# Chunk 0's recurrence started inside the mixture of chunk 1, on eight cores

## The chip, the cores and the metric

The kernel runs on all eight cores of one Trainium2 chip. Each core takes 16 of the 128 batches (32 tokens each, so 512 tokens) and never speaks to another core. The metric is device time in microseconds of the slowest core. Five engines work side by side, each through its own queue in order: TensorE (matmuls and transposes), VectorE, ScalarE (activations and copies), GpSimd and SyncE (DMAs). They meet only at semaphores. A matmul in 32-bit floats shows as several instructions in the trace.

## The reference, cut to what matters

Two transformer-like layers on a tensor `x` of 128 batches, 32 tokens, 128 channels, all in 32-bit floats:

```python
x = x + attention0(adapter0(x, cond))            # softmax attention, 16 heads
x = x + experts0(modulated0(x, cond))            # 8 experts, top 2, and a shared one: "mixture 0/1"
x = x + recurrence(head_mixing(x, cond))         # below
x = x + experts1(generated_linear(x, cond))      # 8 experts, top 2: "mixture 2/3"
```

`head_mixing` computes, for each token, a 16 by 16 softmax over its own heads. The recurrence is a linear attention with a solve at each token, for 16 heads of 8 channels:

```python
h_kk = exp(log_f) * h_kk + beta * k k^T          # 8 x 8 per head
h_kv = exp(log_f) * h_kv + beta * k v^T
o    = solve(h_kk + diag(lamb), q) @ h_kv        # conjugate gradients in the reference
out  = rms_norm(o * sigmoid(gate)) @ Wo
```

## The kernel before, in words

The 512 tokens are four tiles of 128. After the attention phase they are worked as two **chunks** of 256 tokens (two tiles each), and there are four **mixtures**: 0 and 1 are the first expert layer of chunk 0 and chunk 1, 2 and 3 the second. A mixture is a row of **units**, half an expert each: units 0 to 17, 18 to 35, 36 to 51 and 52 to 67. In a unit TensorE multiplies the input by two weight blocks (`unit_up`, L907 and L908), ScalarE takes the Silu of one half, VectorE multiplies the halves (`unit_mul`, L1624), TensorE multiplies that product by the output weights two units later (`unit_down`, L923), and after every second unit ScalarE scales the sum by the router's weight (`expert_scale`) and GpSimd adds it (`expert_add`, L1561). Three PSUM banks (0 to 2) form the ring of the up products, banks 3 and 7 take the down products; an up pair waits for the product three units back in that ring.

The recurrence is not run token by token. For each chunk:

- the head mixing: `k_x2T`, `k_kx`, `k_scores`, `k_max`, `k_sub`, `k_exp`, `k_sum`, `k_probs`, `k_weighted`, `k_oT`, `k_y`. It is a chain that goes back and forth between TensorE, VectorE and ScalarE.
- the projection `m_project`, gates, and the norms of q and k by Newton steps on VectorE (`m_norm_step`), which are short instructions each waiting for the one before;
- the forget factors: `m_own_forgets` (GpSimd), `m_forgets` (TensorE), `m_span` (a scan on VectorE, L1883), `m_blocks` (ScalarE, four copies into a block-diagonal matrix). The blocks lie in the memory of the first layer's up weights `w13`, the spans in that of `w2`, so mixture 1 must be past those weights;
- the states: `m_added` (VectorE, L1868) makes the outer products, `m_states` (TensorE, L1112) multiplies each head's block by them, all tokens at once, and `m_keep` (ScalarE) evicts. There are four **pieces** of eight heads, each in two PSUM banks (0 and 1, or 2 and 3);
- the solve: `m_diagonal`, then `m_elimination` (VectorE, a generator of 32 steps; pivots L1901, columns L1907, products L1929, differences L1937), `m_rhs`, back-substitution `m_back` and `m_out_of_above`, `m_outputs` (L1984), the sum on TensorE (`m_summed`, L1126) and `m_gate`;
- the ending: norm by roots (`s_norm` ... `s_normalize`, L2017), transposes and the generated linear map (`s_ogT`, `s_x3T`, `s_t`, `s_z`), mean square (`s_squares`, L2023), `s_zn`, `s_znT`, router (`s_r1`, `s_logits`, `s_weights`). Then the chunk's second mixture can start.

The order of the work on each engine is written out by hand, in the `then()` functions of the four engines: `units.to(n)` issues the unit work up to unit n − 1, `units.finish(m)` all of mixture m and its tail. Around the change, the order before is this. Mixture 0 runs to its end, with chunk 1's router exponential (`f_e0(1)`) after unit 15's Silu on ScalarE. Chunk 0's head mixing is threaded through mixture 1 (`BEFORE`: its transpose after unit 19, its projection after unit 34). When mixture 1 is finished, chunk 0's states and chunk 1's head mixing alternate on TensorE, and chunk 1's head mixing, chunk 0's norms and elimination alternate on VectorE. Chunk 0's back-substitution alternates with chunk 1's norms, chunk 1's elimination with chunk 0's ending, and mixture 2 starts within chunk 1's back-substitution; chunk 1's ending is threaded through mixture 2.

## Time and profile before

| | |
|---|---|
| median of 3 runs | 344.61 us (343.62 to 367.82) |
| profiled execution, whole | 345.06 us |
| its span, first to last instruction, slowest core | 342.5 us (cores: 339.7 to 342.5) |
| mean granted TensorE clock, by core | 0.905 to 0.915 of full |
| busy, share of the span | TensorE 76%, VectorE 58%, ScalarE 36%, GpSimd 16% |
| chain that ended last, by engine | TensorE 51%, VectorE 23%, issue 15%, ScalarE 5% |

The busy share of an engine is an average over stages that are limited by different things; the rows further down split the span into stages. In the chain of waits each entry is what held up the next; "issue" is time in which the engine waited for nothing that the profile shows. In the timeline a row gives the start, the busy time, engine, line of the kernel, operation, output and inputs with shapes, the number of instructions merged into the row, and in brackets how long the engine was idle before and for whom. The granted clock is a share of TensorE's full clock, of which there are two levels, 1.2 and 2.4 GHz.

### The profile page before, as it was taken

How to read it: one execution, taken by the hardware profiler on the slowest of the kernel's cores; microseconds unless marked ns; L12 is line 12 of the kernel's file. 1: busy time of each engine (PE TensorE's matmuls, PEld its weight loads, DVE VectorE, ACT ScalarE, POOL GpSimd, SP SyncE). 2: the span in 40 equal slices, each digit the busy share in tenths (PEclk: the TensorE clock that was granted, in tenths of full speed). 3: DMA queues.
4: the chain of work that ended last, by engine and by line, in shares of the span. 5: the costliest groups of instructions: out<-in, count | busy, mean ns of one | idle time of the engine just before them, and what ended most of it. 6: DMA issues, size and time to landing. Idle time of an engine off the chain costs nothing.

```text
span 342.5 us, 5556 instructions; the slowest of 8 cores (339.7 to 342.5 us)
## 1 busy us (share of the span) xinstructions
PE 259.9 (76%) x1711; PEld 210.0 (61%) x1711; DVE 199.6 (58%) x428; ACT 124.6 (36%) x264; POOL 56.0 (16%) x70
## 2 busy tenths in 40 slices
PE   1659879988999778879958925573990738999895
PEld 1324536666789657669828915452970626888794
DVE  0117798895854345491598079889409876533431
ACT  1001352434744842540654330033520124236653
POOL 4013331323112120120220000020000000013123
PEclk9999989999999989989996985968797558999999
DMA  7999910000000003000000000000000000000000
GB/s 181 308 325 245 312 32 2 10 1 4 2 2 0 0 5 57 0 2 0 2 2 0 2 0 0 0 1 2 0 0 0 1 0 2 1 3 0 17 0 16
DMA packets 7672, 13.15 MB, mean 38 GB/s; under 512 B 4071, under 2 KB 6413, under 8 KB 6877
## 3 DMA queue, kind: packets, MB, share of 16 engines
q1 hardware_dynamic: 7645, 12.82, 12.9%
q8 instruction: 14, 0.23, 0.3%
q14 instruction: 13, 0.11, 0.1%
HBM read 12.31 MB, written 0.51 MB: 37 GB/s over the span
## 4 chain that ended last, share of the span: by engine, by line
PE 51%; DVE 23%; issue 15%; ACT 5%; POOL 2%; DMA 1%; DVEq 1%; ACTq 0%; POOLq 0%; SPq 0%
PE ps L1112 8%; PE ps L923 7%; PE ps L907 7%; PE ps L908 6%; PE ps L230 5%; PE ps L1032 2%; PE ps L1126 2%; DVE shared L511 2%; PE ps L1042 2%; DVE shared L1929 2%; DVE shared L458 2%; DVE shared L452 2%; DVE shared L1868 1%; ACT L1286 1%; DMA shared<-start 1%
## 5 line engine op out<-in xcount | busy, mean ns | idle before, releaser
L1624 DVE TENSOR_TENSOR p_hid<-p_sil,ps 128x256 f32<-128x256 f32 x68 | 27.8, 419 | 51.5 <-ACT p_sil L1286 51.0
L1286 ACT ACTIVATE p_sil<-ps 128x256 f32<-128x256 f32 x68 | 25.2, 383 | 54.5 <-PE ps L908 50.2
L1112 PE MATMUL ps<-shared,w_w 128*128 128x128 f32 x128 | 29.0, 398 | 9.4 <-DVE shared L1868 9.4
L1112 PEld LDWEIGHTS ps<-shared,w_w 128*128 128x128 f32 x128 | 26.6, 243 | 11.5 <-issue 10.7
L923 PE MATMUL ps<-w_w,p_hid 128*128 128x128 f32 x144 | 23.9, 295 | 7.8 <-DVE p_hid L1624 7.8
L923 PEld LDWEIGHTS ps<-w_w,p_hid 128*128 128x128 f32 x144 | 22.4, 205 | 11.6 <-issue 10.0
L230 PE MATMUL ps<-shared 128*128 128x512 f32 x48 | 26.8, 692 | 1.0 <-ACT shared L358 0.8
L1042 PE MATMUL ps<-w_ident,shared 128*128 128x128 f32 x128 | 16.6, 295 | 10.3 <-DVE shared L1807 10.3
L1286 ACT ACTIVATE shared<-ps 128x256 f32<-128x256 f32 (+4 forms) x28 | 12.7, 476 | 30.9 <-PE ps L946 10.5
L1042 PEld LDWEIGHTS ps<-w_ident,shared 128*128 128x128 f32 x128 | 16.2, 210 | 10.9 <-issue 10.9
L907 PE MATMUL ps<-p_yT,w_w 128*128 128x256 f32 x72 | 22.8, 400 | 0.0
L1286 ACT ACTIVATE p_scaled<-ps,p_cw 128x128 f32<-128x128 f32 x68 | 21.2, 369 | 4.0 <-PE ps L923 2.9
L908 PE MATMUL ps<-p_yT,w_w 128*128 128x256 f32 x72 | 22.0, 387 | 0.0
L923 PEld LDWEIGHTS ps<-w_w_dn,p_hid 128*128 128x128 f32 x128 | 18.7, 191 | 4.7 <-issue 3.2
L923 PE MATMUL ps<-w_w_dn,p_hid 128*128 128x128 f32 x128 | 19.6, 277 | 2.2 <-DVE p_hid L1624 2.1
L1561 POOL TENSOR_TENSOR p_acc<-p_acc,p_scaled 128x256 f32<-128x256 f32 x16 | 12.5, 780 | 50.8 <-ACT p_scaled L1286 50.5
L907 PE MATMUL ps<-p_xnT,w_w_up 128*128 128x256 f32 x64 | 20.3, 400 | 0.0
L1561 POOL TENSOR_TENSOR p_res<-p_res,p_scaled 128x256 f32<-128x256 f32 x16 | 11.6, 724 | 49.1 <-ACT p_scaled L1286 49.0
L908 PE MATMUL ps<-p_xnT,w_w_up 128*128 128x256 f32 x64 | 19.6, 388 | 0.0
L1286 ACT ACT_TABLE_LOAD x13 | 16.7, 1283 | 6.7 <-PE ps L908 3.5
L230 PEld LDWEIGHTS ps<-shared 128*128 128x128 f32 x48 | 9.3, 212 | 11.3 <-issue 11.0
L908 PEld LDWEIGHTS ps<-p_yT,w_w 128*128 128x128 f32 x72 | 14.2, 197 | 2.1
(234 smaller groups left out, 481.5 us busy)
## 6 DMA issues: line engine op xcount, KB each, us to landing
w_w<-w SPq DMA_DIRECT2D x1, 2304.0 KB
w_w_up<-w_up SPq DMA_DIRECT2D x1, 2048.0 KB
shared<-w_qkv SPq DMA_DIRECT2D x1, 1536.0 KB, 8.9
late<-early_rows SPq DMA_DIRECT2D x1, 1183.0 KB, 13.5
w_w<-w SPq DMA_DIRECT2D x1, 1152.0 KB
w_w_dn<-w_dn SPq DMA_DIRECT2D x1, 1024.0 KB
shared<-w_out SPq DMA_DIRECT2D x1, 512.0 KB, 10.9
shared<-start SPq DMA_DIRECT2D x1, 353.0 KB, 4.0
```

The costliest lines, as they stand in the source:

```text
L230: last = nc.tensor.matmul(bank[:, j * 512:(j + 1) * 512], xnT[:, tile, :], w_qkv[:, part * INNER + j * 512:part * INNER + (j + 1) * 512], ...
L452: nc.vector.tensor_tensor(rc[:, i, :].rearrange("p (h f) -> p h f", f=HD), psum.rearrange("p (h f) -> p h f", f=HD), cos[:].unsqueeze(1).b ...
L458: nc.vector.tensor_tensor(rs[:, i, :].rearrange("p (h f) -> p h f", f=HD)[:, :, out], psum.rearrange("p (h f) -> p h f", f=HD)[:, :, other ...
L511: last = nc.vector.transpose(pbd[rows, :, rows], pr[rows, :, :])
L907: nc.tensor.matmul(bank[:, 0:CH], wa, x_in, start=True, stop=True)
L908: nc.tensor.matmul(bank[:, CH:2 * CH], wb, x_in, start=True, stop=True).then_inc(up, 1)
L923: last = nc.tensor.matmul(tile_(DOWN_BANKS[u // 2 % 2], n), tile_(hid[:, u % RING, :], n), weights, start=(which == 0 and n == 0), stop=(w ...
L1042: last = nc.tensor.matmul(tile_(M_BANK[0], n), prod[:, (n * H1 + o) * D:(n * H1 + o + 1) * D], ident[:], start=(o == 0), stop=(o == H1 - 1))
L1112: last = nc.tensor.matmul(state[:, h, :], blocks[:, n, first + h].rearrange("p b n -> p (b n)"), U_[:, n, :, first + h], start=True, stop= ...
L1286: return nc.scalar.activation(out_, in_, func, **kw)
L1561: tt(total, before, scaled[:, at % 2, :], ALU.add).then_inc(acc, 1)
L1624: tt(hid[:, u % RING, :], sil[:, u % RING, :], UP_BANK[u % RING][:, CH:2 * CH], ALU.mult).then_inc(mul, 1)
```

## The change

The instructions' arithmetic stays the same. Their order on four engines changes, with what that needs in PSUM banks and waits:

- Chunk 0's states are made in eight pieces of four heads, one PSUM bank each (4 and 6), so that they don't need the ring's banks; chunk 1 keeps four pieces of eight heads. Some other banks move (`G_BANK`, `FA_BANKS`).
- Chunk 0's spans and blocks wait for the unit of mixture 1 that is past the weights they overwrite, instead of for the mixture's end: the span of tile n for the down product of unit 18 + 4(n + 1) − 1, its blocks for the up product of unit 18 + 8(n + 1) − 1.
- In mixture 1, chunk 0's head mixing is spread over fewer units (transpose after unit 18, projection after unit 28), and gate, forget factors and the first three pieces of chunk 0's states follow inside the mixture.
- Chunk 1's head mixing (`k_x2T(1)` and on) comes after all eight pieces, on TensorE, ScalarE and VectorE; it alternates with chunk 0's elimination.
- Chunk 0's back-substitution comes behind chunk 1's first outer product; chunk 0's root steps come before chunk 1's elimination; the router weights of chunk 0 and mixture 2's first units lie inside chunk 1's elimination. Twelve units of mixture 2 are issued before chunk 1's sum (five before).

The diff, cut to its core. First the helpers:

```diff
-HALF_HEADS = H1 // 2
-PIECES = 2 * NC
+PIECE_HEADS = 4, 8
+PIECES = [NC * H1 // heads for heads in PIECE_HEADS]
...
-    FB_BANK, G_BANK = (ps[:, 6, 0:CH], ps[:, 3, 0:CH]), (ps[:, 3, 0:CH], ps[:, 7, 0:CH])
-    FA_BANKS = (ps[:, 6, :], ps[:, 7, :]), (ps[:, 3, :], ps[:, 7, :])
-    STATES = [ps[:, at:at + 2, :].rearrange("p k (h a) -> p (k h) a", h=4) for at in (0, 2)]
+    FB_BANK, G_BANK = (ps[:, 6, 0:CH], ps[:, 3, 0:CH]), (ps[:, 5, CH:2 * CH], ps[:, 7, 0:CH])
+    FA_BANKS = (ps[:, 6, :], ps[:, 5, :]), (ps[:, 3, :], ps[:, 7, :])
+    STATES = [[ps[:, at:at + heads // 4, :].rearrange("p k (h a) -> p (k h) a", h=4) for at in banks]
+              for heads, banks in zip(PIECE_HEADS, ((4, 6), (0, 2)))]
...
         def k_x2T(c):
             pe.wait_ge(acc, END[c] // 2)
             if c:
-                pe.wait_ge(*m_act[c - 1].done("q"))
+                pe.wait_ge(*m_act[c - 1].done(f"kept{PIECES[c - 1] - 1}"))
...
         def m_states(c, piece):
-            elif c == 0 and piece == 0:
-                pe.wait_ge(mul, END[CHUNKS - 1])
             elif c == 0:
-                pe.wait_ge(*m_act[c].done("gate"))
+                pe.wait_ge(*(g_dve[c].done("span0") if piece else m_act[c].done("q")))
...
         def m_blocks(c, n):
             act.wait_ge(*g_dve[c].done(f"span{n}"))
             if c:
-                act.wait_ge(*m_pe[c - 1].done(f"st{2 * n + 1}"))
+                act.wait_ge(*m_pe[c - 1].done(f"st{last_piece(c - 1, n)}"))
+            else:
+                act.wait_ge(up, FIRST[1] + BLOCK_UNITS * (n + 1))
...
         def m_span(c, n):
             dve.wait_ge(*m_pe[c].done(f"fa{n}"))
+            if c == 0:
+                dve.wait_ge(down, FIRST[1] + SPAN_UNITS * (n + 1))
```

TensorE's order, new lines:

```diff
...
+            units.to(18)
+            units.flush(0)
             generated_weights()
+            units.to(19)
             k_x2T(0)
             k_kx(0)
+            units.to(22)
             k_scores(0, 0)
             k_scores(0, 1)
+            units.to(27)
+            k_mix(0, 0, 0)
+            k_mix(0, 0, 1)
+            k_mix(0, 1, 0)
+            k_mix(0, 1, 1)
+            units.to(28)
             k_y(0)
+            units.to(29)
             m_project(0)
+            units.to(31)
+            m_gate_rank(0)
             m_forgets(0, 0)
+            m_gate(0)
+            units.to(35)
+            m_forgets(0, 1)
+            m_states(0, 0)
+            units.to(36)
+            m_states(0, 1)
+            m_states(0, 2)
+            units.flush(1)
+            m_states(0, 3)
...
+            m_states(0, 7)
             k_x2T(1)
...
             k_y(1)
+            s_early(0)
             m_project(1)
...
+            m_states(1, 0)
+            m_states(1, 1)
+            m_states(1, 2)
             m_summed(0)
+            m_states(1, 3)
             s_ogT(0)
...
             s_r1(0)
+            units.to(48)
             m_summed(1)
+            units.to(51)
             s_early(1)
             s_ogT(1)
             s_x3T(1)
             s_t(1)
             s_z(1)
+            units.to(52)
+            units.flush(2)
             s_znT(1)
+            units.to(53)
             s_r1(1)
```

ScalarE's, new lines:

```diff
+            units.to(12)
             softplus()
+            units.to(18)
+            units.flush(0)
+            generated_weights()
+            units.to(19)
+            k_x2T(0)
+            units.to(20)
+            k_kxdup(0)
+            units.to(21)
             f_e0(1)
+            units.to(22)
             k_scores(0, 0)
             k_scores(0, 1)
+            units.to(24)
             k_exp(0)
+            units.to(28)
             k_y2T(0)
...
+            units.to(34)
             m_blocks(0, 0)
             m_blocks(0, 1)
             m_keep(0, 0)
+            units.to(36)
+            m_keep(0, 1)
+            units.flush(1)
+            m_keep(0, 2)
...
+            m_keep(0, 7)
+            k_x2T(1)
```

GpSimd makes chunk 0's two `m_own_forgets` after `units.to(27)`. VectorE's new order from unit 18 on, repeats counted and the index of a call's step in words (an outline, not the text of the diff; "e" is a step of the elimination, "b" one of the back-substitution):

```text
units.to(18) f_logits(1) k_xk(0) k_kx0(0) k_kx(0) | to(20) k_products(0,0) | to(21) k_products(0,1)
f_weights(1) k_max(0) k_sub(0) | to(24) k_sum(0) k_probs(0) | to(25) k_weighted(0,0,0)
to(26) k_weighted(0,0,1) k_weighted(0,1,0) generated_weights k_weighted(0,1,1) k_xo(0) k_y1(0)
to(28) m_gates(0) | to(29) m_sigmoid(0) norms and roots of chunk 0 to w1 | to(30) a1 u1
to(31) m_key(0) m_beta_key(0) m_span(0,0) | to(33) m_added(0,0) m_span(0,1) | to(36) m_added(0,1)
m_query(0) m_diagonal(0) k_xk(1) k_kx0(1) k_kx(1) 2e k_products(1,0) k_products(1,1) 6e
k_max(1) k_sub(1) 4e k_sum(1) k_probs(1) k_weighted(1,0,0) k_weighted(1,0,1) 2e k_weighted(1,1,0)
3e k_weighted(1,1,1) 5e k_xo(1) 1e k_y1(1) 4e m_gates(1) 2e m_sigmoid(1) 1e m_norms(1) 1e
roots of chunk 1, 1e among them, m_key(1) m_beta_key(1) m_span(1,0) m_added(1,0)
m_rhs(0) m_span(1,1) 8b m_added(1,1) 2b m_query(1) 4b m_outputs(0) m_gate(0) norm and roots of chunk 0
m_diagonal(1) 6e s_squares(0) 1e s_mean_eps(0) 10e s_logits(0) 4e, s_weights(0) between them
to(37) 1e to(38) 1e to(39) 2e to(40) ... to(41) ... to(42) m_rhs(1)
14b with to(43) to to(46) among them, m_outputs(1) | to(48) m_gate(1) norm, first root step of chunk 1
to(49) other root steps, s_normalize(1) s_squares(1) s_mean_eps(1) | to(53) s_logits(1)
to(55) s_weights(1) | to(68)
```

## Rows read from the trace of the kernel before

**Rows 1.** Core 7 by stage: microseconds, busy time (instructions) per engine, clock, DMA
```profile
124.20:171.30 47.10, 41.05 (x278) 36.26 (x277) 23.11 (x41) 18.74 (x52) 7.51 (x9) 0.96 0.07 11
171.30:281.40 110.10, 67.69 (x331) 56.80 (x330) 77.79 (x159) 30.19 (x54) 5.38 (x6) 0.77 0.00 1
257.00:281.40 24.40, 8.32 (x42) 6.64 (x43) 21.10 (x55) 3.43 (x9) 0.70 (x1) 0.57 0.00 0
```

**Rows 2.** Timeline, end of mixture 0: start, length, operation [idle before <- releaser]
```profile
118.45 1.28 ACT L1286 ACT_TABLE_LOAD   x1
...
120.97 2.04 PE L923 MATMUL ps<-w_w,p_hid 128*128 128x128 f32 x8 [2.58 <-DVE p_hid L1624]
...
126.19 0.44 PE L946 MATMUL ps<-w_ident,p_acc 128*128 128x128 f32 x2
```

**Rows 3.** Timeline, second half of mixture 1 and the projection after it
```profile
147.67 1.07 PE L923 MATMUL ps<-w_w,p_hid 128*128 128x128 f32 x4 [2.68 <-DVE p_hid L1624]
...
166.59 0.53 PE L1057 MATMUL ps<-w_wfb,shared 128*128 128x32 f32 x4
```

**Rows 4.** Chain of waits (start, length, what): one group at either clock level
```profile
150.45 0.85 PE ps L923 x4
...
152.18 0.44 PE ps L923 x4
```

**Rows 5.** Timeline, VectorE in mixture 3: first and last of 11 even products
```profile
324.26 0.42 DVE L1624 TENSOR_TENSOR p_hid<-p_sil,ps 128x256 f32<-128x256 f32 x1 [1.84 <-ACT p_sil L1286]
...
337.36 0.42 DVE L1624 TENSOR_TENSOR p_hid<-p_sil,ps 128x256 f32<-128x256 f32 x1 [0.89 <-ACT p_sil L1286]
```

**Rows 6.** Chain of waits: chunk 0's state matmuls, first and last part
```profile
180.88 7.30 PE ps L1112 x32
...
195.59 3.49 PE ps L1112 x16
```

**Rows 7.** Timeline, last state eviction of chunk 0 and the elimination's first step
```profile
199.23 1.02 ACT L1286 ACTIVATE late<-ps 128x1024 f32<-128x1024 f32 x1 [2.73 <-PE ps L1112]
...
200.35 0.43 DVE L1895 TENSOR_TENSOR late<-late,p_lam 128x256 f32<-128x256 f32 x1 [1.79 <-ACT late L1286]
```

**Rows 8.** Timeline of VectorE, chunk 1's head mixing beside chunk 0's states
```profile
181.69 1.33 DVE L1773 TENSOR_TENSOR shared<-shared 128x1152 f32<-128x1152 f32 x1
...
196.60 1.18 DVE L1786 TENSOR_REDUCE shared<-shared 128x32 f32<-128x512 f32 x1 [9.78 <-ACT shared L1286]
```

**Rows 9.** Timeline, ScalarE: the four block copies of one tile
```profile
177.21 2.56 ACT L1286 ACTIVATE w_w<-w_w,w_in_batch 128x512 f32<-128x512 f32 x4 [1.21 <-DVE w_w L1883]
```

**Rows 10.** Timeline, first outer product of chunk 1
```profile
235.28 2.29 DVE L1868 TENSOR_TENSOR shared<-shared 128x2048 f32<-128x2048 f32 x1
```

**Rows 11.** Chain of waits, chunk 1's states and chunk 0's sum
```profile
237.82 14.41 PE ps L1112 x64
...
253.21 3.67 PE ps L1126 x16
```

**Rows 12.** Timeline, chunk 1's elimination beside chunk 0's ending
```profile
257.37 0.42 DVE L1895 TENSOR_TENSOR shared<-shared,p_lam 128x256 f32<-128x256 f32 x1
...
266.38 0.36 DVE L2017 TENSOR_TENSOR shared<-shared 128x256 f32<-128x256 f32 x1
...
273.71 0.38 ACT L1286 ACTIVATE shared<-ps 128x256 f32<-128x256 f32 x1 [1.93 <-PE ps L941]
...
285.48 0.42 DVE L1624 TENSOR_TENSOR p_hid<-p_sil,ps 128x256 f32<-128x256 f32 x1 [2.38 <-ACT p_sil L1286]
...
290.60 1.63 DVE L1984 TENSOR_TENSOR shared<-shared 128x1024 f32<-128x1024 f32 x1
```

**Rows 13.** Timeline, first unit of mixture 3
```profile
315.51 0.60 PE L907 MATMUL ps<-p_xnT,w_w_up 128*128 128x256 f32 x2
```

**Rows 14.** Timeline, VectorE: one root step, in chunk 0 and chunk 1
```profile
172.36 0.79 DVE L1641 TENSOR_TENSOR shared<-shared 128x64 f32<-128x64 f32 x1
...
229.94 0.22 DVE L1641 TENSOR_TENSOR shared<-shared 128x64 f32<-128x64 f32 x1
```

More of the change, by code:

```diff
@@ L1089, in m_states @@
         def m_states(c, piece):
-            n, first, state = pieces(piece)
-            if piece % 2 == 0:
+            n, first, heads, state = pieces(c, piece)
+            if first == 0:
                 pe.wait_ge(*m_act[c].done(f"db{n}"))
@@ L1407, in m_keep @@
         def m_keep(c, piece):
-            n, first, state = pieces(piece)
+            n, first, heads, state = pieces(c, piece)
             act.wait_ge(*m_pe[c].done(f"st{piece}"))
@@ L1512, in then @@
             m_blocks(1, 1)
-            for piece in range(PIECES):
-                m_keep(1, piece)
+            m_keep(1, 0)
+            m_keep(1, 1)
             s_square(0)
+            m_keep(1, 2)
+            m_keep(1, 3)
             s_ogT(0)
@@ L2084, in then @@
         def then():
+            first, second = m_elimination(0), m_elimination(1)
+            back_first, back_second = m_substitution(0), m_substitution(1)
             units.to(11)
@@ L2135, in then @@
+            m_beta_key(0)
             m_span(0, 0)
-            m_key(0)
-            k_kx0(1)
-            m_beta_key(0)
-            k_kx(1)
+            units.to(33)
             m_added(0, 0)
             m_span(0, 1)
+            units.to(36)
+            m_added(0, 1)
+            m_query(0)
+            m_diagonal(0)
+            k_xk(1)
+            k_kx0(1)
+            k_kx(1)
+            next(first, None)
+            next(first, None)
             k_products(1, 0)
-            m_added(0, 1)
@@ L2153, in then @@
+            next(first, None)
             k_sum(1)
-            next(first)
-            next(first)
             k_probs(1)
-            for n in tiles:
-                for which in range(2):
-                    next(first)
-                    next(first)
-                    k_weighted(1, n, which)
-            for _ in range(7):
-                next(first)
+            k_weighted(1, 0, 0)
+            k_weighted(1, 0, 1)
+            next(first, None)
+            next(first, None)
+            k_weighted(1, 1, 0)
@@ L2216, in then @@
-            next(second)
-            s_norm_guess(0)
-            next(second)
-            for step in ROOT_STEPS:
-                s_norm_step(0, step)
-                next(second)
-            s_normalize(0)
-            for _ in range(18):
-                next(second)
+            s_norm(0)
+            s_norm_mean(0)
+            s_norm_guess(0)
+            s_norm_step(0, "w0")
+            s_norm_step(0, "a0")
+            s_norm_step(0, "c0")
+            s_norm_step(0, "u0")
+            s_norm_step(0, "w1")
@@ new lines, in then @@
+            next(second, None)
+            next(second, None)
+            s_logits(0)
+            next(second, None)
+            s_weights(0, "differences")
+            next(second, None)
+            s_weights(0, "compared")
+            next(second, None)
+            s_weights(0, "ranks")
+            next(second, None)
+            units.to(37)
+            next(second, None)
+            units.to(38)
+            next(second, None)
+            s_weights(0, "kept")
+            units.to(39)
@@ new lines, in then @@
+            next(second, None)
+            s_weights(0, "sum")
+            next(second, None)
+            s_weights(0, "over")
+            next(second, None)
+            units.to(40)
+            next(second, None)
+            s_weights(0, "weights")
+            next(second, None)
+            next(second, None)
+            next(second, None)
+            units.to(41)
+            next(second, None)
+            next(second, None)
+            units.to(42)
+            m_rhs(1)
+            next(back_second, None)
```

406 lines of the change are left out of this document (200 added, 206 removed).

## Prediction, made before the changed kernel was built or run

> **What bounds the kernel now.** I read the busy time by stage first [rows 1]. In mixture 1 (124.2 to 171.3) TensorE is busy 41.05 of 47.10 us: that stage is TensorE's. The recurrence that follows, 171.3 to 281.4, is a third of the span and nobody's: VectorE 77.79 of 110.10, TensorE 67.69 at a mean clock of 0.77; in its last piece, 257.0 to 281.4, TensorE has 8.32 us of work at 0.57. There are 30 us and more to be won by moving work, but only along the chain of waits, which I followed next, by milestones.
>
> Mixture 0 ends with a ScalarE table load (1.28 us) before which TensorE stands 2.58 us; chunk 0's transpose for the head mixing starts at 126.19 [rows 2]. Inside mixture 1 TensorE waits another 2.68 us after a table load, and the projection starts at 166.59 [rows 3]; after that wait a group of four matmuls takes 0.85 instead of 0.44 [rows 4], the lower of the two clock levels. A unit takes (337.36 − 324.26)/10 = 1.31 us where nothing disturbs it [rows 5]. Chunk 0's states run from 180.88 to 195.59 + 3.49 = 199.08, 16 instructions in 3.49, so 0.22 each [rows 6]; the last eviction lets VectorE begin the elimination at 200.35 [rows 7]. While TensorE makes those states VectorE mixes chunk 1's heads, and then waits 9.78 us [rows 8]; ScalarE spreads a tile's spans into blocks in 2.56 [rows 9]. Chunk 1's first outer product ends at 235.28 + 2.29 = 237.57 [rows 10]; its states and chunk 0's sum, 14.41 + 3.67, are a TensorE stretch [rows 11]; elimination and outputs of chunk 1 are VectorE's, 257.37 to 290.60 + 1.63 = 292.23 [rows 12]; mixture 3 starts at 315.51 [rows 13], and 27.0 us later the span ends.
>
> **The change, step by step.** I carry a shift: how much earlier each milestone comes. Where a length is not in a row I say it is placed: I walked each engine's queue in its new order with the lengths of the rows.
>
> *1, end of mixture 0.* The router's exponential of chunk 1 leaves ScalarE's queue there and goes behind unit 20. Gone are the 2.58 us and the slow restart (8 matmuls in 2.04 [rows 2], 0.88 at the upper level: 1.1). Unit 19's up pair (1.31 − 0.44 = 0.87) moves behind the transpose. Sum 4.5. The softplus pair and yT(1), pulled one unit forward, cost TensorE at most a few tenths; I take nothing and keep 0.5 as the other end. The two loads now fall where TensorE has 32 score matmuls; late there is unit 21's product, behind the whole router chain on VectorE: a wait of 1.6, placed, charged in step 2. Shift −4.5.
>
> *2, transpose to projection.* 40.4 us now, with units 20 to 34 inside; after, units 19 to 28. Five units less: 6.6. Of the rest, 2.68 is the wait of [rows 3] and 1.8 the slow stretch behind it (four groups at twice 0.44). Five units now stand between scores and mixing, not eight, and three weighted products go out before VectorE returns to a unit. Placed, the stretch takes 29.4 us, 4.4 less than the units explain; bounds 0 and 5.4. The weight move is issued 5 us earlier and used before the last weighted product, 21 us after; nothing, or up to 3 if it lands late. Shift −15.5.
>
> *3, projection to last state.* Now 32.5 us. After: projection, 16 instructions at 0.11, 1.8; units 29 to 35 with what is in flight, 10.1; gate and forget products, mostly 256 and 512 columns wide, 3.2; the same 64 state instructions, 14.4; waits 0.8, placed: 30.3. GpSimd's two forget products now stand ahead of unit 25's add, which ScalarE needs two scales later: nothing. Eight half-size pieces instead of four cost ScalarE eight evictions of at most 1.02 [rows 7], each beside the next piece's 1.8 us on TensorE: nothing; without that cover 0.5 apiece. Three pieces run before mixture 1 is flushed; tile 1's blocks wait until unit 33's up is done, so the others cannot. Shift −17.7, last eviction near 181.8.
>
> *4, chunk 1's head mixing loses its cover.* It ran beside chunk 0's states; now k_xk(1) stands on VectorE behind m_diagonal(0), which waits for all eight pieces. Added between the elimination's start and the outer product's end (now 37.2 us): three 256-wide products of 0.42 [rows 5], two of 1.33 and a maximum of 1.18 [rows 8], a 512-wide subtraction between those, 0.7: 5.8. Hand-overs to TensorE and ScalarE with nothing to fill them: 1.6, placed. A less even weave, some 30 dependent steps with a bubble of 0.13: 4.0. Taken out: right side and back-substitution of chunk 0, now behind the product, −5.0. Sum +6.4; bounds of the 5.6 us of bubbles and hand-overs 2 and 9. Shift −11.3.
>
> *5, states of chunk 1 and chunk 0's sum.* Same instructions [rows 11]; chunk 0's root chain (4.1, placed) now runs beside the fourth piece and its eviction (3.6 + 1.0): +0.1. Shift −11.2.
>
> *6, elimination to outputs of chunk 1,* 34.9 us. The root chain has left: −3.0. s_squares(0) stands behind six steps where it had all but a few ahead of it, and waits: normalised to squared takes 273.71 + 0.38 − 266.38 = 7.7 us [rows 12], of which 5.4 is filled: +2.3. Six more unit products lie in the weave, 0.34 net each: +2.0. Bubbles +1.3. The 2.38 us wait at 285.48 goes, since the Silu load now lies beside elimination steps. Sum +0.2. Shift −11.0.
>
> *7, outputs to mixture 3.* Now 23.3 us, with units 41 to 51 inside. After, units 48 to 51, and chunk 1's chain stands bare. Placed: half the sum and the gate 3.5; square and roots 4.4; transposes to mean 5.7 (the 7.7 of [rows 12] at the upper clock level, and the mean); the products of units 49 to 51, queued behind s_mean_eps(1), flush and normalised transpose 5.0. Together 18.6. Shift −15.7.
>
> *8, mixture 3* keeps its 27.0; its router logits now follow its first unit: +0.5. The output DMAs on SP's queue are as before. Shift −15.2.
>
> **Allowances** for what the rows show but my placing does not. In thin stretches the clock is 0.57 [rows 1] and a group takes 0.85 for 0.44 [rows 4]; the bare tail of step 7 is one: +1.5, bounds 0 and 4. A root step took 0.79 us while GpSimd worked beside it and 0.22 in chunk 1 [rows 14]; in mixture 1 GpSimd adds at every second unit: +0.5, bounds 0 and 1.6. Queueing in mixture 1 that I did not see: +1.0, bounds 0 and 5. Sum +3.0. The profiled execution took 345.06 us, span 342.5 and 2.56 around it; 345.06 − 15.2 + 3.0 = 332.9. The median of the runs shown, 344.61, lies 0.45 lower: **332.5 us**. With all low ends 325, with the high ends 340.
>
> The Trainium skill, "TensorE: Matmul & The Clock Gate", section "What's actually happening", says that the throttled state is the default and that activity releases it; 0.57 in the thin stage agrees, and it speaks against a change that leaves TensorE less to do beside the recurrence. By the row the tail costs 1.5 us; by the rule, applied to every bare stretch, rival B.
>
> **Rivals.**
> *A, mixture 1 starves.* Products of units stand behind long VectorE work (the router chain, 3.3 us placed, weighted products, the outer product of 2.29), and each up pair waits for the product three units back. For it: TensorE idles 13% of this stage now. Against: two of its waits are gone. My placing has 57.1 us of work (18 units, the states, 19 of the rest) in 61.7; at 13% idle it is 65.6, at 20%, were the waits to grow with the queues, 71. Middle: +7.5, 340.
>
> *B, the clock.* Scores and projection of chunk 1 at half speed hold VectorE up (3.4 us, inside the upper bound of step 4), and the tail takes its full 4: +6, 338.5. For it, 0.57 in [rows 1]; against, TensorE comes to the scores straight from 14 us of states.
>
> *C, slower: VectorE's queue at m_diagonal(0).* Everything of chunk 1 waits there. The time is 332.5 plus whatever the last eviction comes after 181.8: up to 194 a gain, from 201 on over 2% slower. The place is a ring of in-order waits: ScalarE holds Silu 34 behind both tiles' blocks (2 × 2.56 [rows 9]) and an eviction, the second blocks wait for VectorE's scan, that for a forget product behind unit 34 on TensorE, and the flush waits for Silu 34. If each hand-over costs its length again (some 10 us) and the five pieces behind wait on ScalarE as well (1.8 each), it is 19, time 352.
>
> *D, the overlap is nominal.* No piece runs before the flush: 24 × 0.225 = 5.4 us later, 338. For it, the wait on unit 33; against, tile 0's blocks need unit 25 only.
>
> **How the numbers follow.** Forecast 0.68, its own range 325 to 338; A 0.11, B 0.08, D 0.07, C 0.06. The range 324 to 342 takes in A, B and D and leaves out C and the ends. Two per cent, about what a measurement here can tell from no change, is 6.9 us: faster means below 337.7. That holds for 0.93 of the forecast and a third of A, B and D: 0.72. Slower is most of C: 0.05. The rest, 0.23, is no change.
>
> **What would show it.** Chunk 0's transpose near 121.6, projection near 151, its last eviction near 182; chunk 1's first outer product ending near 226, its elimination starting near 246; mixture 2's first product near 265; mixture 3 near 300, with TensorE's clock low just ahead of it. A last eviction after 190 means A or C; an outer product after 230 with the eviction on time, step 4; mixture 3 after 304 with the outputs on time, step 7.

## The result, and the profile after

The changed kernel takes **331.74 us** (median of four runs, 330.59 to 333.30), 0.9643 of the kernel before with a 95% interval of 0.9553 to 0.9734: faster. In some executions of these kernels two or more cores run at a lower clock from some point on; the ratios, the ranges of time and the cores that I read leave those out, except that e4's ratio counts one such execution (331.17). The profiled execution took 332.87 us with a span of 330.9 on core 0, the slowest; the other cores end between 324.5 and 329.4.

By stage (start:end, length, then busy time and instructions of TensorE, its weight load, VectorE, ScalarE and GpSimd, granted clock, DMA share, GB/s), answering [rows 1]:

```profile
151.20:171.30 20.10, 19.57 (x106) 15.72 (x105) 12.04 (x25) 12.32 (x33) 4.63 (x6) 1.00 0.01 2
182.50:226.00 43.50, 24.74 (x134) 20.02 (x134) 36.15 (x70) 9.54 (x21) 2.05 (x2) 0.80 0.00 1
246.00:279.50 33.50, 27.22 (x135) 22.65 (x136) 28.47 (x77) 11.06 (x30) 4.28 (x5) 0.75 0.01 1
```

The rows above are core 0's. To set beside them, the kernel before on core 7, from chunk 0's transpose to the end of its states and from chunk 1's elimination to its outputs, and then the first of these two stretches in the changed kernel:

```profile
126.20:199.10 72.90, 61.54 (x370) 54.58 (x368) 39.22 (x62) 30.33 (x73) 9.44 (x11) 0.93 0.05 8
257.40:292.20 34.80, 17.62 (x82) 14.23 (x82) 28.47 (x82) 7.25 (x18) 1.43 (x2) 0.66 0.00 1
```

```profile
120.96:181.70 60.74, 56.16 (x335) 48.67 (x334) 35.45 (x63) 31.23 (x73) 10.39 (x11) 1.00 0.06 9
```

TensorE now idles 4.58 us on the first stretch, where it idled 11.36. On the second, the third row above, it has 27.22 us of work beside VectorE's 28.47, where it had 17.62 beside the same 28.47. The milestones, from the timeline of core 0:

```profile
106.45 0.38 PE L952 MATMUL ps<-w_ident,x 128*128 128x128 f32 x2
...
120.96 0.38 PE L952 MATMUL ps<-w_ident,p_acc 128*128 128x128 f32 x2
...
151.22 0.53 PE L1060 MATMUL ps<-w_wfb,shared 128*128 128x32 f32 x4
...
165.03 1.96 PE L1109 MATMUL ps<-shared,w_w 128*128 128x128 f32 x8
...
168.14 3.91 PE L1109 MATMUL ps<-shared,w_w 128*128 128x128 f32 x16
...
170.38 0.42 DVE L1651 TENSOR_TENSOR p_hid<-p_sil,ps 128x256 f32<-128x256 f32 x1 [3.31 <-ACT p_sil L1299]
...
172.78 8.89 PE L1109 MATMUL ps<-shared,w_w 128*128 128x128 f32 x40
...
182.51 0.43 DVE L1925 TENSOR_TENSOR late<-late,p_lam 128x256 f32<-128x256 f32 x1 [7.84 <-ACT late L1299]
...
187.71 6.13 PE L1038 MATMUL ps<-shared,w_ident 128*128 128x144 f32 x32 [3.23 <-DVE shared L1800]
...
223.48 2.27 DVE L1895 TENSOR_TENSOR shared<-shared 128x2048 f32<-128x2048 f32 x1
...
245.92 0.42 DVE L1925 TENSOR_TENSOR shared<-shared,p_lam 128x256 f32<-128x256 f32 x1
...
253.29 0.42 DVE L2061 TENSOR_REDUCE p_ms<-shared 128x2 f32<-128x256 f32 x1 [2.13 <-ACT shared L1299]
...
277.09 2.36 DVE L2022 TENSOR_TENSOR shared<-shared 128x1024 f32<-128x1024 f32 x2
...
295.00 1.22 PE L913 MATMUL ps<-p_xnT,w_w_up 128*128 128x256 f32 x2
...
300.88 1.19 PE L913 MATMUL ps<-p_xnT,w_w_up 128*128 128x256 f32 x2 [0.82 <-ACT p_xnT L1299]
...
303.43 1.20 PE L913 MATMUL ps<-p_xnT,w_w_up 128*128 128x256 f32 x2
```

In order: chunk 1's first transpose (a mark in the attention phase, ahead of every edit), chunk 0's transpose, its projection, three pieces of its states inside the mixture, the product of unit 34 held 3.31 us, the five pieces behind the flush (the last down products of the mixture), the elimination, chunk 1's scores, its first outer product, its elimination, the squares, the outputs, and the tail with the first units of mixture 3.

The core shown before reached the first mark at 107.01, this one at 106.45, so 0.56 of each difference is not the change's. Less that, the shifts are: chunk 0's transpose 4.7 ([rows 2]), projection 14.8 ([rows 3]), elimination of chunk 0 17.3 ([rows 7]), end of chunk 1's first outer product 11.3 ([rows 10]), its elimination 10.9 and outputs 12.2 ([rows 12]), first unit of mixture 3 14.1 ([rows 13]), end 11.0. So on this core 3 us that had been won are lost inside mixture 3, where the change only puts the router's logits behind the first unit: from [rows 13] to the end of the span it took 27.0 us, here it takes 30.0.

The loss belongs to some cores only. The tail (from chunk 1's gate to mixture 3) and mixture 3 on core 0, then on core 3, then the tail on core 6, then the last stage ahead of mixture 3 of the kernel before on core 7 (columns as above):

```profile
282.33:300.88 18.55, 15.90 (x83) 12.69 (x81) 6.07 (x18) 5.93 (x19) 2.14 (x3) 0.73 0.00 0
300.88:330.90 30.02, 25.50 (x132) 22.41 (x132) 8.46 (x26) 13.92 (x39) 7.23 (x10) 0.88 0.03 10
```

```profile
281.64:297.92 16.28, 13.47 (x83) 10.37 (x81) 6.07 (x18) 5.94 (x19) 2.15 (x3) 0.90 0.00 0
297.92:324.90 26.98, 22.11 (x132) 19.79 (x132) 8.45 (x26) 13.96 (x39) 7.25 (x10) 0.97 0.04 11
```

```profile
282.56:297.56 15.00, 11.98 (x82) 9.10 (x81) 6.08 (x18) 5.94 (x19) 2.15 (x3) 1.00 0.00 0
```

```profile
292.40:315.50 23.10, 22.89 (x151) 20.08 (x151) 9.34 (x29) 10.43 (x32) 4.77 (x7) 1.00 0.01 1
```

The same 83 and 132 instructions of TensorE take core 0 5.3 us longer than core 3, at a mean clock of 0.73 against 0.90 and 0.88 against 0.97. Over all eight cores the length of the tail follows its clock: 18.5 to 18.6 us at 0.72 to 0.73 (cores 0, 1, 4), 17.7 at 0.81 (core 5), 16.2 to 16.3 at 0.89 to 0.90 (cores 2, 3, 7), 15.0 at 1.00 (core 6). Mixture 3 takes 26.9 to 27.0 on all of them but core 0. Before, eleven units filled that tail (22.89 of 23.10 us busy) at 1.00. The change used seven of them up earlier, and the tail now stands on the clock.

### The profile page after: what moved, and what is told of

Its sections match the earlier page's. It is cut to its first block, busy times and chain, and to the rows that moved or that the text cites. A ratio compares the mean times of both kernels' runs of the same rounds, so it can differ in the third digit from the quotient of the medians.

```text
span 330.9 us, 5575 instructions; the slowest of 8 cores (324.5 to 330.9 us)
## 1 busy us (share of the span) xinstructions
PE 267.5 (81%) x1711; PEld 214.7 (65%) x1711; DVE 199.5 (60%) x428; ACT 125.7 (38%) x268; POOL 57.5 (17%) x70
## 4 chain that ended last, share of the span: by engine, by line
PE 55%; DVE 22%; issue 11%; ACT 7%; POOL 2%; DVEq 1%; DMA 1%; POOLq 0%; ACTq 0%; SPq 0%
PE ps L1109 8%; PE ps L913 7%; PE ps L929 7%; PE ps L914 7%; PE ps L230 5%; PE ps L1038 3%; PE ps L1047 2%; PE ps L947 2%; PE ps L1123 2%; DVE shared L458 2%; DVE shared L452 2%; ACT shared L1299 2%; DVE shared L511 1%; ACT L1299 1%; POOL shared L429 1%
## 5 line engine op out<-in xcount | busy, mean ns | idle before, releaser
L1651 DVE TENSOR_TENSOR p_hid<-p_sil,ps 128x256 f32<-128x256 f32 x68 | 27.5, 416 | 36.1 <-ACT p_sil L1299 33.8
L929 PEld LDWEIGHTS ps<-w_w,p_hid 128*128 128x128 f32 x144 | 20.8, 191 | 7.3 <-issue 6.0
L929 PE MATMUL ps<-w_w,p_hid 128*128 128x128 f32 x144 | 22.2, 279 | 3.3 <-DVE p_hid L1651 3.1
L913 PE MATMUL ps<-p_xnT,w_w_up 128*128 128x256 f32 x64 | 22.9, 445 | 0.8 <-ACT p_xnT L1299 0.8
L929 PEld LDWEIGHTS ps<-w_w_dn,p_hid 128*128 128x128 f32 x128 | 20.2, 209 | 4.8 <-issue 3.2
L914 PE MATMUL ps<-p_xnT,w_w_up 128*128 128x256 f32 x64 | 22.1, 432 | 0.0
L929 PE MATMUL ps<-w_w_dn,p_hid 128*128 128x128 f32 x128 | 21.0, 295 | 1.4 <-DVE p_hid L1651 1.2
L913 PE MATMUL ps<-p_yT,w_w 128*128 128x256 f32 x72 | 22.1, 388 | 0.0
L914 PE MATMUL ps<-p_yT,w_w 128*128 128x256 f32 x72 | 21.4, 379 | 0.0
L1584 POOL TENSOR_TENSOR p_acc<-p_acc,p_scaled 128x256 f32<-128x256 f32 x16 | 13.5, 842 | 39.8 <-ACT p_scaled L1299 39.7
L230 PEld LDWEIGHTS ps<-shared 128*128 128x128 f32 x48 | 9.5, 215 | 11.1 <-issue 10.9
L914 PEld LDWEIGHTS ps<-p_xnT,w_w_up 128*128 128x128 f32 x64 | 14.2, 222 | 2.5
## 6 DMA issues: line engine op xcount, KB each, us to landing
shared<-w_out SPq DMA_DIRECT2D x1, 512.0 KB, 11.1
```

Of the source, the lines that this page charges most:

```text
L230: last = nc.tensor.matmul(bank[:, j * 512:(j + 1) * 512], xnT[:, tile, :], w_qkv[:, part * INNER + j * 512:part * INNER + (j + 1) * 512], ...
L913: nc.tensor.matmul(bank[:, 0:CH], wa, x_in, start=True, stop=True)
L914: nc.tensor.matmul(bank[:, CH:2 * CH], wb, x_in, start=True, stop=True).then_inc(up, 1)
L929: last = nc.tensor.matmul(tile_(DOWN_BANKS[u // 2 % 2], n), tile_(hid[:, u % RING, :], n), weights, start=(which == 0 and n == 0), stop=(w ...
L1584: tt(total, before, scaled[:, at % 2, :], ALU.add).then_inc(acc, 1)
L1651: tt(hid[:, u % RING, :], sil[:, u % RING, :], UP_BANK[u % RING][:, CH:2 * CH], ALU.mult).then_inc(mul, 1)
```

## The experiments

All are edits of the changed kernel. The table gives, in us after each core's own first transpose of chunk 1, the range over its cores in the profiled execution; the last column is the median time, or the range of the executions that count. Without filler (explained at e6) the way from chunk 1's outputs to mixture 3 takes 17.9 to 21.5 us, by core and execution, whatever the edit; so what an edit is worth is read at the milestones ahead of it, and the times carry the chance of the tail besides.

| kernel | chunk 0's elimination | chunk 1's first outer product ends | chunk 1's elimination | mixture 3 | end | time |
|---|---|---|---|---|---|---|
| before, the core shown | 93.3 | 130.6 | 150.4 | 208.5 | 235.5 | 344.6 |
| changed | 76.1–76.2 | 119.3–121.2 | 139.3–141.2 | 191.8–195.4 | 218.8–224.5 | 331.74 |
| e1 | 79.1–81.8 | 122.2–125.8 | 142.3–145.8 | 197.5–200.1 | 224.5–227.1 | 338.1 |
| e2 | 80.8–81.0 | 124.4–125.3 | 144.4–145.3 | 195.9–200.3 | 222.9–230.4 | 338.75 |
| e3 | 77.2–77.3 | 121.2–121.7 | 141.2–141.7 | 192.2–195.9 | 219.2–222.9 | 331.1–334.9 |
| e11 | 79.7–79.8 | 124.1–124.7 | 144.1–144.7 | 194.9–196.6 | 221.9–223.5 | 333.1 |
| e12 | 80.2–83.0 | 124.3–128.0 | 144.4–148.0 | 196.9–202.0 | 223.9–230.5 | 335.6–338.5 |
| e4 | 76.7–76.9 | 114.6–116.2 | 134.6–136.2 | 188.4–189.0 | 215.3–216.0 | 327.4–327.5 |
| e5 | 76.1–76.2 | 120.4–120.9 | 140.4–140.9 | 191.5–192.6 | 218.5–219.6 | 328.4 |
| e7 | 76.1–76.2 | 119.4–120.8 | 139.4–140.8 | 191.0–191.8 | 218.0–218.8 | 327.75 |
| e8 | 76.7–76.9 | 114.7–116.1 | 134.7–136.2 | 185.8–188.1 | 212.8–215.1 | 323.85 |
| e9 | 76.7–76.9 | 114.7–116.1 | 134.7–136.1 | 185.9–187.0 | 212.9–214.1 | 322.35 |
| e10 | 76.7–76.9 | 114.7–116.1 | 134.7–136.1 | 185.6–186.8 | 212.6–213.8 | 322.16 |

### What the gain consists of: e1, e2, e3, e11, e12

**e1, the router's exponential back** (ratio 0.9816, 0.9767 to 0.9864):

```diff
 # ScalarE                          # VectorE
+units.to(16)                       +f_logits(1)
+f_e0(1)                             units.to(18)
 units.to(18)                       -f_logits(1)
 units.flush(0)
...
-units.to(21)
-f_e0(1)
```

> The changed kernel (331.7 us), with the router's exponential of chunk 1 back at the end of mixture 0 (ScalarE after unit 15, its logits on VectorE ahead of units 16 and 17). My step 1: TensorE stands 2.6 us again and restarts slowly (1.1), so chunk 0's transpose starts near 124.6 instead of 120.96; of that the wait of 1.69 at 134.4 goes. Time 333.7 to 335.4. Rival: the stall is taken up by what waits in mixture 1; the projection stays at 151 and the time at 331 to 332.

Timeline of core 2:

```profile
116.02 1.28 ACT L1299 ACT_TABLE_LOAD   x1 [1.57 <-DVE p_s L1763]
...
117.55 1.28 ACT L1299 ACT_TABLE_LOAD   x1
...
120.07 1.37 PE L929 MATMUL ps<-w_w,p_hid 128*128 128x128 f32 x8 [3.09 <-DVE p_hid L1651]
...
124.92 0.46 PE L952 MATMUL ps<-w_ident,p_acc 128*128 128x128 f32 x2
```

The stall is back (3.09), and the eight matmuls behind it take 1.37, where twelve of them take 1.58 in e3 below. Chunk 0's transpose comes 4.5 later on most cores (3.0 to 5.4), the elimination by the same, and nothing downstream takes it up. My 3.7 was low.

**e2, the pieces behind the flush; e3, the same with two Silus moved; e11, the recurrence behind the mixture.**

```diff
 # e2, TensorE                      # e2, ScalarE
 m_forgets(0, 1)                     m_blocks(0, 1)
-m_states(0, 0)                     -m_keep(0, 0)
 units.to(36)                        units.to(36)
-m_states(0, 1)                     -m_keep(0, 1)
-m_states(0, 2)                      units.flush(1)
 units.flush(1)                     +m_keep(0, 0)
+m_states(0, 0)  ...                +m_keep(0, 1)
 # e3, ScalarE: units.to(36) stands between m_blocks(0, 0) and m_blocks(0, 1)
 # e11: besides, m_span and m_added (VectorE) and m_blocks (ScalarE) of chunk 0 behind units.to(36)
```

> The changed kernel with all eight pieces of chunk 0's states behind mixture 1's flush (the blocks, spans and outer products stay inside the mixture). As my rival D priced it: 24 instructions at 0.225, the last eviction 5.4 us later, near 188, time 337. Rival: TensorE is full from 151 to 171 in the changed kernel (19.57 of 20.10), so the order of its work there is worth nothing: the flush comes some 5 us earlier, the last eviction stays within 1 us of 182.4 and the time within 1 us of 331.7.

> The run before with the pieces behind the flush had its last eviction 4.9 us later: its trace shows TensorE waiting 1.35 and 2.68 us for the last products of mixture 1, and ScalarE holding Silu 34 and 35 behind tile 1's blocks (2.56). Here the same kernel with both Silus ahead of tile 1's blocks. If the pieces in the mixture only fill that hole of ScalarE's making, the flush comes some 4 us earlier and the last eviction is back within 1 us of the changed kernel's (76.1 us after chunk 1's first transpose), time 331 to 333. If the overlap is worth its 24 instructions by itself, as rival D priced it, the last eviction stays near 81 us after that transpose and the time near 338.

Timeline of core 0, first of e2, then of e3:

```profile
165.60 2.56 ACT L1299 ACTIVATE w_w<-w_w,w_in_batch 128x512 f32<-128x512 f32 x4 [2.23 <-DVE w_w L1913]
...
165.91 0.68 PE L929 MATMUL ps<-w_w,p_hid 128*128 128x128 f32 x4 [1.35 <-DVE p_hid L1651]
...
168.06 0.36 ACT L1299 ACTIVATE p_sil<-ps 128x256 f32<-128x256 f32 x1
...
169.27 2.05 PE L929 MATMUL ps<-w_w,p_hid 128*128 128x128 f32 x8 [2.68 <-DVE p_hid L1651]
...
171.11 14.14 PE L1109 MATMUL ps<-shared,w_w 128*128 128x128 f32 x64
```

```profile
163.40 0.36 ACT L1299 ACTIVATE p_sil<-ps 128x256 f32<-128x256 f32 x1
...
164.85 0.38 ACT L1299 ACTIVATE p_sil<-ps 128x256 f32<-128x256 f32 x1 [0.57 <-PE ps L914]
...
165.73 2.56 ACT L1299 ACTIVATE w_w<-w_w,w_in_batch 128x512 f32<-128x512 f32 x4 [0.50 <-DVE w_w L1913]
...
166.04 1.58 PE L929 MATMUL ps<-w_w,p_hid 128*128 128x128 f32 x12 [1.35 <-DVE p_hid L1651]
...
167.46 14.12 PE L1109 MATMUL ps<-shared,w_w 128*128 128x128 f32 x64
```

In e2 the elimination starts 4.9 later, as rival D had priced it and not as my rival theory had it. But the cause is another: ScalarE waits 2.23 for tile 1's span and then copies its blocks for 2.56, with the Silus of units 34 and 35 queued behind; TensorE waits 1.35 and 2.68. With those Silus ahead (e3) the second wait is gone, the flush is one row of 1.58, and the elimination comes only 1.1 later than in the changed kernel (ratio 0.9653, 0.9576 to 0.9730). So the pieces inside the mixture fill a hole that the order on ScalarE makes; by themselves they are worth 1.1.

> The headline undone: the changed kernel with chunk 0's spans, outer products, blocks and states all behind the last units of mixture 1 (forget products and keys stay); the head mixing of chunk 0 keeps its early place. If only the order on TensorE counts, the flush comes 5 to 6 us earlier, then one span (1.2), tile 0's blocks (2.56) and the states in a row (14.1): the elimination starts near 78.5 us after chunk 1's first transpose instead of 76.1, time 334. If the early spans, blocks and products are worth their whole length (1.2 + 2.56 + 2.3) beside the 1.1 that the pieces brought: 82, time 338.

Timeline of core 0:

```profile
167.68 2.56 ACT L1299 ACTIVATE w_w<-w_w,w_in_batch 128x512 f32<-128x512 f32 x4 [2.23 <-DVE w_w L1912]
...
170.59 14.43 PE L1109 MATMUL ps<-shared,w_w 128*128 128x128 f32 x64 [3.37 <-ACT w_w L1299]
```

TensorE has 3.37 us to wait for the first blocks; the elimination starts 3.6 later (79.7), between my two numbers and nearer the first (ratio 0.9682, 0.9632 to 0.9731). That is the worth of the change's headline, 3.6 us at that milestone of the 17.3. In the whole time it is only 1.4 (333.1 for 331.74): on e11's profiled cores the tail took 15.0 to 16.4, so the chance of the tail's clock hides most of what the headline brings.

**e12, five units back ahead of the projection as well.** `units.to(27)`, `(28)`, `(29)` become 32, 33, 34 on the engines that have them, the gate, forgets, blocks and states go behind `units.to(36)` and the flush.

> Step 2 and the headline undone together: the changed kernel with five more units of mixture 1 ahead of chunk 0's mixing, y, projection and key work (27, 28, 29 become 32, 33, 34), and its gate, spans, blocks and states behind the flush. The projection comes five units later, near 51.3 us after chunk 1's first transpose (44.8 in the changed kernel). If the early projection pays by itself, this comes on top of the run with the recurrence behind the mixture (elimination at 79.7): 85 to 86, time 339. If it pays only through what stands in the mixture's shadow, the chain projection, norms, key, outer product, blocks (some 12.5), states in a row (14.1) and eviction (0.9) starts at 51.3 and ends near 79 to 80.5: 333 to 334.5, no later than with the recurrence alone undone.

The projection comes 5.4 later (50.1 to 50.3), the elimination at 80.2 to 83.0, median 81.8: 0.5 to 3.3 past e11, near the second theory. On core 1, one of the latest, a pair of forget products takes 2.08 (1.02 on core 0 of e11), the lower level; the second row is the elimination's first step there:

```profile
166.97 2.08 PE L1086 MATMUL ps<-shared,w_same_batch 128*128 128x512 f32 x2
...
189.14 0.43 DVE L1920 TENSOR_TENSOR late<-late,p_lam 128x256 f32<-128x256 f32 x1 [12.36 <-ACT late L1297]
```

So of the 17.3, e1 accounts for 4.5 and e12 for about 5.7 (81.8 − 76.1). Of the remaining 7, the milestones place 4.8 ahead of the projection: from chunk 0's transpose to its projection lie fifteen units before and in e12 alike, and they take 40.4 us before and 35.6 in e12. TensorE's wait of 2.68 and the slow group behind it [rows 3, rows 4] stood there; no run brings them back alone. Some 2 come behind the projection (33.8 us to the elimination before, 31.6 in e12), where chunk 1's head mixing, which stood among chunk 0's states, is out of them. That I can only assign by subtraction.

### What the change gives back: e4, e5, e8, e10

**e4, chunk 1's first head-mixing steps beside the states** (ratio 0.9539, 0.9482 to 0.9596):

```diff
-M_BANK = S_BANK = ps[:, 4, 0:CH], ps[:, 5, 0:CH]
+S_BANK = ps[:, 4, 0:CH], ps[:, 5, 0:CH]
+M_BANK = S_BANK, (ps[:, 0, 0:CH], ps[:, 5, 0:CH])     # the transpose of chunk 1 in bank 0
...
 # TensorE                          # VectorE
 m_states(0, 4)                      m_query(0)
+k_x2T(1)                           -m_diagonal(0)
 m_states(0, 5)                      k_xk(1); k_kx0(1); k_kx(1)
+k_kx(1)                            -next(first); next(first)
 m_states(0, 6)                      k_products(1, 0); k_products(1, 1)
 m_states(0, 7)                     +m_diagonal(0)
 k_scores(1, 0)                     +next(first); next(first)
```

> The changed kernel with chunk 1's transpose, key product, five key operations on VectorE and the copy moved ahead of m_diagonal(0), beside the last four pieces of chunk 0's states; for it the transpose goes to another bank of PSUM. My step 4: that work lost its cover; 0.42 x3 + 2.62 on VectorE and 1.6 of hand-overs leave the path, the two inserts hold the states up by 0.7. The elimination starts near 183.2, chunk 1's scores start there too, the first outer product ends near 220.5 instead of 225.75, time 326 to 327. Rival: the weave's dependent steps set the pace of that stage, not the lost cover; the outer product ends at 224 to 226, time 330.5 to 332. Second rival: GpSimd's last two adds end at 175.3, the transpose waits for them with five pieces queued behind; the last eviction moves past 184 and eats half of the gain.

Timeline of core 0:

```profile
176.91 0.42 DVE L1718 TENSOR_TENSOR shared<-ps,p_style 128x256 f32<-128x256 f32 x1 [2.07 <-PE ps L953]
...
180.67 2.63 DVE L1800 TENSOR_TENSOR shared<-shared 128x1152 f32<-128x1152 f32 x2 [0.61 <-ACT shared L1299]
...
182.30 4.10 PE L1038 MATMUL ps<-shared,w_ident 128*128 128x144 f32 x32
...
183.32 0.43 DVE L1925 TENSOR_TENSOR late<-late,p_lam 128x256 f32<-128x256 f32 x1
...
219.28 2.27 DVE L1895 TENSOR_TENSOR shared<-shared 128x2048 f32<-128x2048 f32 x1
```

Everything up to the two products lies under the states, which it holds up by 0.7. The scores follow the states without a gap and take 4.10 instead of 6.13. Core by core (0, 1, 6 and 7) the outer product ends 4.3 to 6.6 us earlier and mixture 3 starts 3.4 to 6.8 earlier. The transpose needs bank 0 for it, since the new small pieces of the states use bank 4; the wait for the last eviction moves from the transpose to the second scores.

**e5, the squares two steps later** (ratio 0.9531, 0.9482 to 0.9581): on VectorE two `next(second)` move from behind `s_weights(0, "weights")` to ahead of `s_squares(0)`.

> The changed kernel with s_squares(0) and all that follows it on VectorE two elimination steps later (column 1 and the second products, 1.7 us). My step 6: the wait for the squares (1.1 to 2.1 us, by core) stands on VectorE's path and goes; the chain of chunk 0 is not held, its squares land when they did. Outputs of chunk 1 end 1.1 to 2.1 earlier, time 330. Rival: mixture 2's first products and the router's logits come late by as much as the elimination is ahead, the wait moves there; 331 to 332.

The wait for the squares is gone; VectorE now waits on the Silus of mixture 2 (core 0):

```profile
267.22 0.42 DVE L1651 TENSOR_TENSOR p_hid<-p_sil,ps 128x256 f32<-128x256 f32 x1 [0.28 <-ACT p_sil L1299]
...
269.84 0.42 DVE L1651 TENSOR_TENSOR p_hid<-p_sil,ps 128x256 f32<-128x256 f32 x1 [0.62 <-ACT p_sil L1299]
```

The 2.13 is core 0's; in the changed kernel cores 0 and 5 wait 2.1, the others 1.1 to 1.4. From chunk 1's diagonal to its gate cores 0 and 5 take 36.3 to 36.4 there and 35.7 here, the others 35.4 to 35.7 there and 35.7 to 36.0 here: some 0.7 of the longest wait is won and nothing of the shorter ones, near what the rival said. The time is lower all the same because the tail took 15.0 to 16.4 on all eight cores and mixture 3 took 27.0. Why that edit should bring that about I can't show.

> The changed kernel with chunk 1's first head-mixing steps beside the states of chunk 0 (the run of that alone: first outer product 4.3 us earlier, 327.4) and s_squares(0) two steps later. If both costs stand one behind the other on VectorE's path, they add: 325.5 to 326.5. Rival: the earlier chain meets a new wait (the squares still late, or mixture 2's first products), 327 to 328.

323.85 (0.9408, 0.9362 to 0.9454): less than either alone, and less than forecast. The short tail (15.0) on seven of its cores is part of that; whether the squares are, e10 tells below.

### The tail: e6, e7, e9, e10

**e6 and e7, filler.** `filler(n)` on TensorE issues n matmuls into partitions 64 to 127 of bank 6, which nobody reads:

```diff
 # e6                                # e7
+filler(12); s_ogT(0); filler(6)     
+filler(16); s_znT(0); filler(6)     
+filler(10); m_summed(1)             
+filler(4); s_ogT(1); filler(6)      +filler(2); s_ogT(1); filler(3)
 s_znT(1)                             s_znT(1)
+filler(6)                           +filler(3)
```

> The changed kernel with 66 matmuls (64 columns stationary, 128 moving, result read by nobody) put into TensorE's gaps beside both closing chains of the recurrence: ahead of and between the steps after the states of chunk 1, ahead of chunk 1's sum, and between the steps up to mixture 3. Clock theory (my rival B's cause, and the part of step 8 that was missed): TensorE holds the upper level; VectorE's wait of 2.1 us at 253.3 goes, the tail's 8.5 us of half-speed work (290.9 to 299.4) shrinks by about 3, the first units of mixture 3 take 0.6 per pair instead of 1.2 (2.5 to 3 less): time 324 to 326. Rival: the filler doesn't hold the clock, or the tail is VectorE's and ScalarE's and hides TensorE's speed; the filler's own time on the path comes on top, 332 to 335.

331.68 in one of six executions; the other five took 340.4 to 342.1. Timeline of core 0, two of the fillers:

```profile
244.68 2.83 PE L1183 MATMUL ps<-w_ident 128*64 128x128 f32 x24
...
252.90 3.71 PE L1183 MATMUL ps<-w_ident 128*64 128x128 f32 x32
```

A filler matmul is two instructions and takes 0.236 us, twice what I had put in: 12 of them overfill a gap of 1.64. Mixture 2 starts 1.5 later than in the changed kernel (both measured on core 0) and chunk 1's sum 3.1 later; but mixture 3 takes 27.0. Each theory had half.

> The filler of the earlier run was too long: a piece of it took 0.236 us, so its 12 ahead of chunk 0's chain took 2.83 where the gap was 1.64. But behind it the tail ran faster: from the mean of squares to the last transpose 2.7 instead of 4.6, mixture 3 27.0 instead of 30.0. Here 8 pieces in the tail alone: 2 behind the early products of chunk 1, 3 behind its first transpose, 3 behind its last. Clock theory: TensorE keeps the upper level from 288 on, the tail's half-speed work shrinks and mixture 3 takes 27; 326 to 328. Rival: 1.9 us of filler is too little to hold the level; 331 to 332.

The tail and mixture 3 of e7's slowest core, 3:

```profile
283.49:298.57 15.08, 14.15 (x98) 10.76 (x97) 6.07 (x18) 5.94 (x19) 2.15 (x3) 1.00 0.00 0
298.57:325.60 27.03, 22.12 (x132) 19.79 (x132) 8.46 (x26) 13.96 (x39) 7.24 (x10) 0.99 0.04 11
```

With 1.9 us of work more, the tail takes 15.08 at a clock of 1.00 instead of 18.55 at 0.73, and mixture 3 27.03 instead of 30.02. On the eight cores the tail takes 15.0 to 15.1, no more than the 15.0 of core 6 of the changed kernel without the filler. All cores end within 0.8 us of each other; 327.75, ratio 0.9519 (0.9487 to 0.9551). The gap between core 0 and core 3 of the changed kernel was the clock's.

> The changed kernel with chunk 1's first head-mixing steps beside the states and the 8 pieces of filler in the tail. The first alone brought its outer product 4.3 to 6 us earlier, the second put all cores on the fast course through the tail (11.1 from gate to mean of squares, mixture 3 in 27.0). If the two costs stand in different places they add: outer product 115 us after chunk 1's first transpose, end 212.5 to 213.5 after it, 321.5 to 323. Rival: with TensorE busier a pair of cores falls to a clock of 0.86 as in two runs of the first; 327 and more.

> The run before in this list with s_squares(0) two elimination steps later as well. As my step 6 has it, the wait of 1 to 2 us is on VectorE's path: 1 to 2 us faster than without. As the trace of that edit alone has it (from the diagonal to chunk 1's sum 31.8 us with and without the wait), the wait only moves: within 0.5 us of it.

e9 takes 322.35 (0.9345, 0.9329 to 0.9362): the two costs add, e4's edit is worth 5.4 on top of e7 (327.75 − 322.35). One of its five executions took 331.82, the rival's course. e10 takes 322.16. The squares on core 0 of e9, then of e10:

```profile
248.04 0.42 DVE L2069 TENSOR_REDUCE p_ms<-shared 128x2 f32<-128x256 f32 x1 [2.06 <-ACT shared L1307]
```

```profile
248.50 0.41 DVE L2069 TENSOR_REDUCE p_ms<-shared 128x2 f32<-128x256 f32 x1
```

On the four cores of e9 with such a wait, diagonal to gate takes 36.3 to 36.6, in e10 35.7: 0.7 to 1.0 of the 2.06 is won. The two cores of e9 that end last wait 1.3 and take 35.9, so the time moves by 0.2 only. e9 and e10 are the fastest versions, 22.6 us below the kernel before in the same runs (344.93).

## Why the prediction was right, and where it was not

332.5 was forecast, 331.74 came. By its own steps, each as its length, predicted and then measured on the profiled cores (less the 0.56):

| step | predicted | measured |
|---|---|---|
| 1 end of mixture 0 | −4.5 | −4.7 |
| 2 transpose to projection | −11.0 | −10.1 |
| 3 projection to last state | −2.2 | −2.5 |
| 4 head mixing of chunk 1 bare | +6.4 | +6.0 |
| 5 states of chunk 1 | +0.1 | +0.4 |
| 6 elimination to outputs | +0.2 | −1.3 |
| 7 outputs to mixture 3 | −4.7 | −1.9 |
| 8 mixture 3 | +0.5 | +3.0 |
| allowances | +3.0 | in the rows above |
| sum | −12.2 | −11.1 |

Steps 1 to 5 hold, and e1 and e4 (with e9) show the reason given for the first and the fourth at work: the router's exponential with its table loads, for which TensorE stood, and work that lost its cover. In step 4 there is luck too: chunk 1's scores took 6.13 us at a mean clock of 0.67, where e4's took 4.10 at 1.00. The sum had no term for that, only its upper bound, so its other terms were some 2.4 too large; no run parts them. Of step 2's 10.1, e12 shows 5.3 to be the five units (6.6 forecast); the 4.8 besides (4.4 forecast) is where it placed a stall and slow groups, which no run tests singly. Rival A did not come: TensorE is busy 56.16 of 60.74 us from chunk 0's transpose to its last state, near the 57.1 in 61.7 that I had placed. Rival C did not come, though its place is real: the product of unit 34 was held 3.31. What it says of a late eviction e2 confirms: the elimination starts 4.9 later there, and the outer product ends 3 to 5 later.

**The clock's term was mis-sized.** I took 1.5, with 4 as the upper end, for the tail alone, and let mixture 3 keep its 27.0. On the profiled core it is 3.5 in the tail (18.55 − 15.08) and 3.0 in mixture 3 (30.02 − 27.03): 6.5, beyond the bound. In the medians, e7 wins 4.0 (331.74 − 327.75), just at it; by core the tail lost 0 to 3.6. I had not asked what had kept the clock up before. The stage was full, 22.89 of 23.10 us at 1.00, with the eleven units that the change in part spends earlier; e7 shows that added work keeps it up, no run puts the units back. Half of rival B was thus true on cores 0, 1, 4 and 5. The other half, chunk 1's scores partly at the lower level, is in the trace (6.13 at 0.67) and part of e4's gain. In e7 added work made the tail shorter, 15.08 at 1.00 for 18.55 at 0.73. The statement weighed in the prediction (the Trainium skill, "TensorE: Matmul & The Clock Gate", section "What's actually happening": activity releases the throttled state) agrees with that.

**Step 6 charged a wait in full that costs little.** The wait for the squares came (2.13 for the 2.3 foreseen), but taking it away moves the gate by 0.7 to 1.0 and the time by 0.2 (e10). Step 6 came out 1.5 better than forecast. Of the 1.5 allowed for GpSimd and queueing the shifts up to chunk 0's elimination ask for 0.4 (17.3 for 17.7). Both made room for the clock: steps 7 and 8 came 5.3 worse than forecast, against 1.5 allowed. The total is near because these errors cancel, which is luck. It is luck, too, that the profiled execution is 12.2 shorter (345.06 − 332.87), the very sum forecast: 1.1 of it is the earlier first mark (0.56) and less time around the span, which no step claims.

**Rival D's price was right for a wrong reason**: 4.9 in e2 for 5.4, but e3 shows that ScalarE's order, not 24 matmuls without cover, makes it.

Two sums of the prediction don't come out. Rival A's middle is 6.7 (65.6 and 71 against 61.7), not 7.5. And the 340 at the upper end has the high ends of the allowances only; with those of steps 1, 2 and 4 it is some 348.

## What to carry to other kernels

When a change takes work out of a thin stage, ask what TensorE's clock was in that stage and what held it there; a few matmuls whose result nobody reads can be cheaper than the lower clock. Eight were (e7); 66, put into other gaps as well, overfilled them (e6). When work is moved under a busy stage, follow what it pushes aside: here chunk 1's head mixing lost its cover for want of one PSUM bank, and that bank was worth 5.4 us. A wait in a timeline is a cost only by as much as taking it away moves the next milestone: here at most 1.0 of 2.1.
